# Second layer's expert loop: the turned hidden rows copied by ScalarE in two parts

**Trace summary.** One profiled execution on the slowest core, in us unless ns is written; L12 is line 12 of the kernel. 1 busy time (PEld: TensorE's weight loads), 2 busy tenths in 40 slices (PEclk: granted clock), 3 DMA queues, 4 the chain that ended last, 5 costly groups with the idle time before them and its releaser, 6 DMA issues. The chain is left out here.

```text
span 1313.2 us, 26054 instructions
## 1 busy us (share of the span) xinstructions
PE 1231.0 (94%) x9183; PEld 931.9 (71%) x9184; DVE 758.4 (58%) x1547; ACT 662.9 (50%) x1471; POOL 694.6 (53%) x686
## 2 busy tenths in 40 slices
PE   4999897999999999999999989999799989999976
PEld 2777656888888888888888876776656645555545
DVE  6787774444444454554444436777569455555544
ACT  2777854544545554554555437666231144444443
POOL 5565305666656555655566453332027747777750
PEclk9999998999999999999999999999789999999998
DMA  7334343444444444444455458000400168887858
GB/s 257 49 58 66 57 145 113 109 104 106 107 104 106 107 104 92 93 94 108 112 112 113 117 117 314 24 6 2 160 3 0 33 190 243 237 236 234 231 142 320
DMA packets 139032, 161.72 MB, mean 123 GB/s; under 512 B 79142, under 2 KB 104364, under 8 KB 137649
## 3 DMA queue, kind: packets, MB, share of 16 engines
q1 hardware_dynamic: 104656, 106.23, 26.6%
q0 software_dynamic: 32256, 52.46, 19.4%
q10 hardware_dynamic: 2016, 1.71, 0.4%
HBM read 122.60 MB, written 39.85 MB: 124 GB/s over the span
## 5 line engine op out<-in xcount | busy, mean ns | idle before, releaser
L1402 POOL DMA_INDIRECT x_dram<-e_y,rows x128 | 217.4, 1699 | 191.0 <-ACT e_y L1511 165.7
L1546 DVE TENSOR_TENSOR e_hid<-e_sg,bank 128x512 f32<-128x512 f32 x128 | 88.1, 688 | 128.3 <-PE bank L1437 94.8
L1498 ACT CAST e_hidden_hi<-e_hid 128x512 fp32r<-128x512 f32 x128 | 79.4, 621 | 161.4 <-DVE e_hid L1546 161.4
L1437 PE MATMUL bank<-e_xg_hi,e_w_hi 128*128 128x512 f32 x512 | 159.0, 392 | 2.0 <-issue 2.0
L1340 POOL DMA_INDIRECT spare<-xn_dram,rows x128 | 124.9, 976 | 64.2 <-issue 38.4
L1437 PE MATMUL bank<-e_xg_hi,e_w_lo 128*128 128x512 f32 x512 | 158.2, 390 | 0.0
L1437 PE MATMUL bank<-e_xg_lo,e_w_hi 128*128 128x512 f32 x512 | 158.1, 390 | 0.0
L1549 DVE TENSOR_TENSOR e_hidden_lo<-e_hid,e_hidden_hi 128x512 fp32r<-128x512 f32 x128 | 88.7, 693 | 87.9 <-ACT e_hidden_hi L1498 87.9
L2102 PE MATMUL bank<-w,e_xT 128*64 128x384 f32 x320 | 111.9, 492 | 2.2 <-DVE e_wt L2207 1.7
L1511 ACT ACTIVATE e_y<-bank,shares 128x256 f32<-128x256 f32 x128 | 60.7, 474 | 105.4 <-PE bank L1450 105.1
L2102 PE MATMUL bank<-e_wt,e_xT 128*64 128x384 f32 x320 | 112.0, 493 | 0.0
(11 more groups left out here) (329 smaller groups left out, 2630.9 us busy)
## 6 DMA issues: line engine op xcount, KB each, us to landing
w<-in_L_ffn_w SPq DMA_DIRECT2D x48, 512.0 KB
kT<-in_L_down SPq DMA_DIRECT2D x108, 192.0 KB
wgu<-in_L_gate_up SPq DMA_DIRECT2D x8, 1536.0 KB, 9.2
V<-in_L_down SPq DMA_DIRECT2D x52, 192.0 KB
kT<-ys_dram SPq DMA_DIRECT2D x4, 1024.0 KB, 8.3
xn_dram<-V SPq DMA_DIRECT2D x5, 512.0 KB, 11.1
X<-in_x SPq DMA_DIRECT2D x4, 512.0 KB, 9.2
b_cT<-in_ctx_p SPq DMA_DIRECT2D x4, 512.0 KB, 11.8
```

The lines of the kernel that those rows point to most:

```text
L1402: nc.gpsimd.indirect_dma_start(out=x_dram[:, :], out_offset=bass.IndirectOffsetOnAxis(ap=rows[:, e, q:q + 1], axis=0), in_=y[q][:, :], in_ ...
L1437: last = nc.tensor.matmul(bank[f % 2][:, :], w[:, k * F0 + f * 128:k * F0 + (f + 1) * 128], x[:, k, h * SLOTS:(h + 1) * SLOTS], start=(w, ...
L1498: nc.scalar.copy(hidden[0][:, f, :], hid[f % 2][:, :]).then_inc(hi_sb, 1)
L1546: nc.vector.tensor_tensor(hid[f % 2][:, :], sg[f % 2][:, :], U_BANK[f % 2][:, :], ALU.mult).then_inc(hid_sb, 1)
```

**Timings so far.**

| | us |
|---|---|
| median of three runs | 1312.74 |
| lowest and highest run | 1307.31, 1315.9 |
| the profiled execution, its own time | 1314.94 |
| its span, from first to last instruction | 1313.2 |
| mean granted clock of TensorE over the span | 0.977 |

**Task.**

```python
x = x + jnp.tanh(g_xattn[0]) * _L0_xattn_ref(_layernorm(x), ctx_1024, ctx_1024, ...)
x = x + jnp.tanh(g_ffn[0]) * _L0_ffn_ref(_layernorm(x), ...)
x = x + jnp.tanh(g_xattn[1]) * _L1_xattn_ref(_layernorm(x), ctx_1024, ctx_1024, ...)
x = x + jnp.tanh(g_ffn[1]) * _L1_ffn_ref(_layernorm(x), ...)

def _L1_ffn_ref(hidden_states, router_w, w_gate, w_up, w_down, sh_gate, sh_up, sh_down, sh_gate_w):
    ...                                                     # x: 2048 x 256, TOP_K = 4, E = 32, I = 192
    combine = jnp.sum(jax.nn.one_hot(topk_idx, E) * topk_w[..., None], axis=1)
    g = jnp.einsum('th,ehi->tei', x, w_gate)
    u = jnp.einsum('th,ehi->tei', x, w_up)
    act = jax.nn.silu(g) * u
    eo = jnp.einsum('tei,eih->teh', act, w_down)
    routed = jnp.einsum('te,teh->th', combine, eo)
    ...
    return (routed + sh).reshape(orig_shape)
```

**Patch.**

`HT` becomes two banks, 4 and 5: the first transpose goes to bank 4, the second and third to bank 5. Each of the three transposes increments `ht_ps`. ACT copies in two parts: 128 columns from bank 4 once the first transpose is done, then 256 columns from bank 5 once the third is done; each part increments `ht_sb`. In `down`, the wait for `ht_sb` moves from ahead of the wait for `y_sb` to the products themselves: the first third waits for the first part, the second third for the second part.

```diff
-        XT, GU, HT, Y = r.banks[0:2], r.banks[2:4], r.banks[4], r.banks[6:8]
+        XT, GU, HT, Y = r.banks[0:2], r.banks[2:4], r.banks[4:6], r.banks[6:8]
...
                 for c in range(3):
-                    last = nc.tensor.transpose(HT[:, c * PT:(c + 1) * PT], hid[t // 2 % 2][:, c, :, :].rearrange("p s n -> p (s n)"),
-                                               r.ident[:, :])
-                last.then_inc(ht_ps, 1)
+                    nc.tensor.transpose(HT[min(c, 1)][:, c * PT:(c + 1) * PT], hid[t // 2 % 2][:, c, :, :].rearrange("p s n -> p (s n)"),
+                                        r.ident[:, :]).then_inc(ht_ps, 1)
...
-                pe.wait_ge(ht_sb, t // 2 + 1)
                 if t >= 2:
                     pe.wait_ge(y_sb, t)
                 for c in range(3):
+                    if c < 2:
+                        pe.wait_ge(ht_sb, t + c + 1)
...
             def take_hidden(t):
-                act.wait_ge(ht_ps, t // 2 + 1)
-                nc.scalar.copy(hidT[:, :, :].rearrange("p c t -> p (c t)"), HT[:, 0:3 * PT]).then_inc(ht_sb, 1)
+                act.wait_ge(ht_ps, t // 2 * 3 + 1)
+                nc.scalar.copy(hidT[:, 0, :], HT[0][:, 0:PT]).then_inc(ht_sb, 1)
+                act.wait_ge(ht_ps, t // 2 * 3 + 3)
+                nc.scalar.copy(hidT[:, 1:3, :].rearrange("p c t -> p (c t)"), HT[1][:, PT:3 * PT]).then_inc(ht_sb, 1)
```

**Predicted.** PE was taken as the bound (94% busy), with ScalarE's copy on its path every turn. 0.33 gained less a 0.08 new wait, times 39 turns, gave 9.8 us off the median 1312.74: forecast 1303, range 1295 to 1310.5.

**Effect.** New time over old: 0.9929, so faster.

| us | before | after |
|---|---|---|
| median of 20 runs | 1315.01 | 1306.43 |
| lowest and highest run | 1304.54 to 1317.08 | 1293.79 to 1310.82 |
| ratio of the times | | 0.9929, 95% interval 0.9906 to 0.9952 |
| the profiled execution, its own time | 1314.94 | 1307.36 |
| its span | 1313.2 | 1305.6 |

The change takes 0.7% off, 8.6 us between the medians and 7.6 between the two profiled executions.

What follows compares the result with a forecast made beforehand.

Steps and rivals of the forecast that it cites:

- The sum: Whole loop: a turn gains 0.33 - 0.08 = 0.25 us, 39 times, 9.8 us in all.
- The two parts: ScalarE's copy L2168: 266 ns for 128 columns and 372 for 256, 0.16 us more ScalarE time a turn.
- I take 1144.05: ScalarE: first part of the copy starts then, set by the gate ahead of it, instead of 1144.17.
- With the same 0.25 ... 0.33 a turn: PE: down products start 0.25 us behind the first part's end, 1144.57 instead of 1144.90, so 0.33 earlier.
- The wait added in the down products: PE, ahead of the second third: second part is there 0.14 us before it is wanted, so cost nothing.
- Increments on each transpose: PE's hidden-row transposes: the new increments cost nothing, between 0 and 0.05 us a turn.
- The new wait for weights: PE ahead of the up products, for VectorE's weight copy: 0 to 0.14 us a turn, taken as 0.08.
- The rival: POOL takes the place of the copy: gathers still meet weight copies, POOL holds the turn, about 1306.7 us; chance 0.21.
- The DMA share: DMA engines in the loop: share rises from 0.82 to 0.86 at a 5.26 us turn, costed at nothing.

Runs made afterwards that it cites:

- e5: Kernel before, only the down products' wait for `ht_sb` moved behind that for `y_sb`: mean turn 5.394 us against 5.507, 1310.72 us, ratio 0.9983.
- e4: Changed kernel with VectorE's first weight copy of a turn, and its register load, between its two gate products: mean turn 5.255, 1303.0 us, ratio 0.9906 to before.
- e8: e3 with SP loading both experts' numbers of a tile at once: mean turn 5.227, 1302.89 us, ratio 0.994 to the kernel before.
- e9: e8 loading only two thirds of the down weights' bytes: mean turn 5.172, 1301.93 us, one execution.
- e3: Changed kernel with VectorE's and ScalarE's register loads for the next first weight copy made earlier, copies left in place: mean turn 5.283, 1295.19 us, ratio 0.987 to before.
- e7: Changed kernel with every second tile's scatter moved behind the loop: mean turn 5.240 us against 5.274; turns only, one execution.

**Why the prediction was right, and where its steps were off.**

The time lies in the range, 3.4 above the forecast of 1303, and 2.3 of these are the kernel before, whose median over 20 runs is 1315.01 and not 1312.74. The mechanism was the right one. A turn gains 0.233, predicted 0.25; 39 of them are 9.1 us, predicted 9.8. But two terms were mis-sized, the start of the down products by 0.08 and the new wait by 0.09 a turn. That the first error doesn't show in the turn is no luck: the up products begin 0.10 behind VectorE's copy whenever the down products end. Reckoned along VectorE it is luck. The sum put the up products 0.19 behind the copy's end (1145.92 to 1146.11), and they are 0.10 behind it; but the copies end 0.10 later against the up products of the turn before (5.17 in the mean, 5.07 before the change), which the sum didn't have.

- **The two parts.** 266 and 372 ns were worked out, and the lines' rows have just these:

```profile
L2168 ACT COPY e_hidT<-bank x40: 266/266/267, 1063.7 to 1266.3; 128x128 f32<-128x128 f32 x40
...
L2170 ACT COPY e_hidT<-bank x40: 372/373/373, 1063.9 to 1266.6; 128x256 f32<-128x256 f32 x40
```

- **The first part's start: the step "I take 1144.05" was 0.11 late.** That is 0.40 behind the end of the up products; it came 0.29 behind (1143.72 against 1143.43), before the gate's row had ended (1143.79). The gap of 0.14 that I had allowed as ScalarE's own doesn't exist between these two.
- **"With the same 0.25 ... 0.33 a turn": 0.41.** Two things were wrong here. Of the 0.25, 0.11 was a wait that the diff moves, and the prediction has no term for that move: it put it at nothing without a reason (e5). And with a first part this early the delay no longer decided: PE is busy until 1144.34, and the part is there at about 1143.99 + 0.14 = 1144.13. The turn's gain is bounded by PE's own work, 2.73 + 0.48 + 0.44 + 1.46 = 5.11.
- **The wait added in the down products: nothing**, as worked out; 0.6 us in one wait in the whole loop.
- **Increments on each transpose: nothing.** Three transposes still take 0.55 in the timeline (0.48 in the chain, from 0.49). The Trainium skill's 26 ns for each increment ("TensorE: Matmul & The Clock Gate", section "The cost: per-tile semaphore tail"), a figure there for products packed as tiles of the array, doesn't show here.
- **The new wait for weights: "I take 0.08" was 0.17** (0.406 - 0.233). I named the right line, VectorE's copy, and bounded it by the delay from that copy to PE. That delay is a steady 0.10 (median 0.102). What I had left out is ahead of the copy: I took VectorE's weights as fixed against the up products, but the register load between the token copies and the weights varies, and the idle time ahead of the copy with it, from 0.20 to 0.70. Before, that lay in the shadow of the copy on ScalarE. It fits with it that turns which were all alike now differ.
- **POOL took no place.** Its gathers got shorter, as argued, from a median of 1.11 us to 0.97 in the rows of the largest group between 1070 and 1256, before and after:

```profile
L2067 POOL DMA_INDIRECT xt<-xn_dram,tile_rows x44: 960/1106/1309, 1069.2 to 1255.1; - x44
```

```profile
L2067 POOL DMA_INDIRECT xt<-xn_dram,tile_rows x45: 960/967/1305, 1071.5 to 1251.7; - x45
```

  PE waits for no gathered row in these turns. The rival was right for a kernel one step faster (e4, e8, e9). The Trainium skill ("SBUF — State Buffer", section "SBUF: two separate sides") would have every gather or scatter that begins inside one of VectorE's weight copies held up until the copy ends. For gathers the trace agrees: of the 70 after, the 37 that begin inside such a copy have a median of 1.02 and go up to 1.32, the longer the more of the copy is left (but for two that begin in its first 0.05); the 33 others have 0.96 and at most 1.00. No scatter begins inside one, before or after, so the rule had nothing to act on there.
- **The DMA share** is 0.89 in the long stretch; predicted 0.86. It costs nothing yet.
- **The loop as a whole** gained 8.16 (224.24 to 216.08, from the first transposes to the end of the last down products), less than 39 turns of 0.233. In the profile after, the first up products ran at the lower clock level, 0.52 of full over 3.40 us:

```profile
1055.20:1058.60 3.40, 3.40 (x14) 1.69 (x12) 1.24 (x3) 1.46 (x3) 0.44 (x1) 0.52 0.74 195
```

  The same 3.40 us from the first up product have 1.00 in the kernel before. That is some 1.7 us lost at the start, by an estimate from these two numbers. It shows in some of the experiments' profiles and not in others, and I found no link to the change. The last turns give as much back (from the 38th start to the end 19.69 before, 17.98 after).

**What to carry to other kernels.**

When a copy on the path is cut, look up what stood in its shadow on every other engine and how much that varies: not only the durations but the register loads and waits ahead of them, since a step that varies under cover becomes the new tail. Put the wait that is satisfied last at the end of a queue's waits; a satisfied one behind it is paid for on the path. And when a median turn falls but the mean doesn't, as in e3, follow the few long turns to the next bound (here POOL's pace, in e9), and profile the same kernel twice before a small step is put down to an edit: e3's mean turn was 5.283 in one execution and 5.219 in another.

**What I had not expected of the hardware.**

A wait that is already satisfied costs about 0.11 us on PE when it stands behind the late one (0.25 against 0.14 from copy to product, 5.507 against 5.394 a turn). And a register load from SBUF isn't of fixed price. These are VectorE's and ScalarE's loads of the turn shown above, some 0.1 and 0.3 behind the beginning of the scatter at 1144.32, against a median of 306 ns:

```profile
L2208 DVEq TENSOR_LOAD <-tile_expert x1: 676/676/676, 1144.4 to 1144.4; - x1
```

```profile
L2158 ACTq TENSOR_LOAD <-tile_expert x1: 632/632/632, 1144.6 to 1144.6; - x1
```

That an indirect transfer's beginning goes with slow loads is what e7 supports, with a scatter beside these two and a gather beside ScalarE's slow loads there. Not every load beside one is slow, so what decides it is open.
